# A three-stage attention and gated feed-forward kernel on eight cores: denominators in mid-unit, GpSimd's work redistributed, one weight load held back

## The chip, the cores and the metric

One Trainium2 chip, eight cores, one launch. Each core computes 512 rows of the output by itself; no core waits for another. The metric is the device time of the slowest core in microseconds. The engines are named as the profile names them: PE (TensorE), DVE (VectorE), ACT (ScalarE), POOL (GpSimd) and SP (SyncE, which here only issues DMAs).

## What is computed

The reference, cut to what matters:

```python
x = x + tanh(g_xattn) * attention(layernorm(x), ctx, ctx, mask)      # 16 heads of width 32
x = x + tanh(g_ffn) * ffn(layernorm(x))
# attention: q, k, v = x @ W.T + b; softmax(q k / sqrt(32) - 10000 (1 - mask)) v
# ffn: logits = (x @ m1) @ m2 + mb, shape (32, 64); one unit of 64 is chosen in each of 32 groups by argmax;
#      relu(x @ w1) at the chosen units alone, times w2, + b2
```

x has 4 x 1024 rows of 512, the context 4 x 2048 rows of 512. A core has 512 query rows and all 2048 context rows of its batch. Most products are made in two float16 parts, high and low (three matmuls in place of one float32 product, `pair_product`, lines 145 to 147).

## The kernel before

It runs in three stages that follow each other on every engine: `project`, `attend` and `ffn`. Each is written as one program for each engine, in order, and the engines meet only at semaphores.

**project** makes K, Q and V. `STEPS` is the order of its work: four K steps for context chunk 0, four T steps (x, normalized, is transposed by PE, line 598), four Q steps (line 630), then V and K steps for all chunks. SP loads in the order of its program: k and chunk 0 in halves, x, q, v, the mask spread over the partitions, the gates, chunk 1, and so on; `load("q")` waits for the low part of k, `load("v")` for that of chunk 0. A loaded float32 tensor is split: ACT copies the high part (line 427, one instruction for each half), then DVE or POOL subtracts it for the low part (POOL line 377 for q and v). ACT also takes every finished bank out of PSUM (`leave`: line 448 for K, 454 for T, 452 for Q). ACT's order before the change is: k and chunk 0, the square root of the norm, both halves of q, then `leave` for K, K, K, K, T, T, T, T, then v, then the Q steps. PE's queries (line 630) need both high halves of q and the T steps' high parts; its first V step needs both low halves of v. Beside this w1 and w2 are loaded, split and written to memory in 16 pieces (ACT line 463, POOL line 395), to be loaded again later.

**attend** runs over 32 units, eight for each of four groups of four heads. A unit has eight scores (PE line 1004, four matmuls each, into a ring of three banks, four in the last group), each followed by an exponential on ACT (line 907). In the first 23 units PE also makes six or seven slots for each unit: scores of later groups, of which DVE takes the maximum (line 940), in a ring of two banks. `values(u - 1, half)` (line 1061) comes at score 2 and at score 6 of unit u. Two units make a quad, sixteen in all. The sums over the keys: POOL adds the four blocks of probabilities of a quad for three of the four heads, two of four in the last group (lines 858, 863, 868, one instruction each), DVE adds the rest (line 958), and `denominators(quad)` multiplies both into bank 7 (line 1067, six or eight matmuls). It stands at the end of every odd unit from 3 on, for the quad before. POOL has other work between quads: bv scaled by the gate (line 872, behind quad 2), that product added to the four blocks of x (line 877, behind quads 3, 5, 7 and 9), the low part of m1 (line 880, behind quad 8). At the end come the last values and sums; ACT copies the low half of the last group's output and then the denominators (line 928) out of PSUM.

**ffn** runs over 16 items (four blocks of 128 rows, four column blocks each). Ahead of it PE turns the denominators and the heads (lines 1458, 1467), DVE makes the first block of rows and its norm (lines 1308 to 1342). An item on PE is `first` (12 matmuls with w1), `logits` of the item after, and `second` (12 matmuls with w2) of the item three before. DVE, for item u: `activations(u)` (line 1404, one PSUM and one SBUF input), then `mask(u + 1)`: a maximum (line 1389), a comparison (line 1391), a running count (line 1397, `tensor_tensor_scan`, both inputs in SBUF); then `low(u)` (line 1364, both inputs in SBUF). ACT writes the high part, `high(u)` (line 1257), between activations and low. SP transposes the pair by DMA. Between items 3 and 11 DVE also makes the rows of the blocks two and three: `scaled_heads` (line 1308), `residual` (line 1313, both inputs in SBUF), `statistics`, `norm` (lines 1334 to 1342), `xT_lo` (line 1346). PE turns the rows of a block at line 1478 when `norm` is done, and its `controller` product waits for `xT_lo`. POOL scales b2 (line 1224) and adds it to each block (line 1230).

The order of DVE within an item, as it is written:

```python
            activations(u)
            ...
            if u + 1 < ITEMS:
                mask(u + 1)
            ...
            if 0 < u < LAST:
                low(u)
```

## Time and profile before

| | us |
| --- | --- |
| median of 3 runs, slowest core | 412.36 |
| lowest and highest of them | 410.44, 413.23 |
| the profiled execution, slowest core | 411.5 |
| its span, from first to last instruction (core 7) | 409.7 |
| spans of its eight cores | 404.5 to 409.7 |
| busy in the span: PE, DVE, ACT, POOL | 385.0, 331.7, 212.0, 247.8 |

The profile is of one execution, and 1.8 us of its time lie around the span. A row of the timeline is: start, duration, engine, line, operation, output and inputs with their shapes, how many instructions are merged in it, and in square brackets how long the engine stood idle ahead of it and who ended that. A busy PE is not a PE at its peak, since the ends of its matmuls are modelled and overlap.

### The profile page before, as it was taken

How to read it: one execution, taken by the hardware profiler on the slowest of the kernel's cores; microseconds unless marked ns; L12 is line 12 of the kernel's file. 1: busy time of each engine (PE TensorE's matmuls, PEld its weight loads, DVE VectorE, ACT ScalarE, POOL GpSimd, SP SyncE). 2: the span in 40 equal slices, each digit the busy share in tenths (PEclk: the TensorE clock that was granted, in tenths of full speed). 3: DMA queues.
4: the chain of work that ended last, by engine and by line, in shares of the span. 5: the costliest groups of instructions: out<-in, count | busy, mean ns of one | idle time of the engine just before them, and what ended most of it. 6: DMA issues, size and time to landing. Idle time of an engine off the chain costs nothing.

```text
span 409.7 us, 8369 instructions; the slowest of 8 cores (404.5 to 409.7 us)
## 1 busy us (share of the span) xinstructions
PE 385.0 (94%) x3327; PEld 160.4 (39%) x3327; DVE 331.7 (81%) x652; ACT 212.0 (52%) x370; POOL 247.8 (60%) x125
## 2 busy tenths in 40 slices
PE   0979999999999999999999999999989997999996
PEld 0434343343333333333333333333364443545443
DVE  1754899899989999999999999667669999696751
ACT  3274254644446777777878777999931111111100
POOL 1062477999755999999999999999940100101010
PEclk9989999999999999999999999999999999999999
DMA  7999999999995730230006000360001141322230
GB/s 198 266 267 227 242 179 289 268 301 296 324 317 208 223 114 2 94 113 2 4 2 207 2 2 2 92 205 17 17 11 26 27 78 30 72 54 51 53 77 26
DMA packets 41271, 51.06 MB, mean 125 GB/s; under 512 B 20096, under 2 KB 29968, under 8 KB 40976
## 3 DMA queue, kind: packets, MB, share of 16 engines
q1 hardware_dynamic: 36624, 33.75, 31.4%
q0 software_dynamic: 4608, 16.78, 13.3%
q8 instruction: 26, 0.43, 0.4%
q14 instruction: 13, 0.11, 0.1%
HBM read 29.11 MB, written 9.44 MB: 94 GB/s over the span
## 4 chain that ended last, share of the span: by engine, by line
PE 59%; DVE 24%; POOL 6%; issue 5%; ACT 3%; DMA 2%; SPq 0%; POOLq 0%; ACTq 0%; DVEq 0%
PE banks L1004 11%; PE banks L145 11%; PE banks L147 10%; PE banks L146 10%; DVE maxima L940 9%; PE banks L1061 6%; PE banks L679 3%; DVE banks L958 3%; POOL arena L858 2%; PE banks L630 2%; PE banks L1067 2%; DVE arena L1397 2%; DMA arena<-in_ctxT 2%; POOL arena L863 2%; PE banks L648 2%
## 5 line engine op out<-in xcount | busy, mean ns | idle before, releaser
L907 ACT ACTIVATE arena<-banks 128x512 f32<-128x512 f32 x256 | 134.8, 618 | 30.9 <-PE banks L1004 29.3
L940 DVE TENSOR_REDUCE maxima<-banks 128x1 f32<-128x512 f32 x144 | 92.8, 685 | 9.1 <-PE banks L1004 9.1
L1004 PE MATMUL banks<-Q_stack,K_stack 98*32 98x512 f16 x1024 | 98.4, 381 | 0.6
L521 DVE CUSTOM_DVE_ANT_0 banks<-banks,arena 128x512 f32<-128x512 f32 x112 | 73.8, 718 | 5.9 <-PE banks L679 5.8
L1061 PE MATMUL banks<-arena,V 128*32 128x512 f32 x512 | 71.6, 594 | 0.7 <-ACT arena L893 0.7
L1004 PE MATMUL banks<-K_stack,Q_stack 97*32 97x512 f16 x576 | 65.4, 383 | 2.9 <-DVE maxima L940 2.2
L1230 POOL TENSOR_TENSOR V<-V,arena 128x512 f32<-128x512 f32 x4 | 5.1, 1267 | 92.4 <-PE banks L147 92.4
L958 DVE TENSOR_TENSOR banks<-banks,arena 128x512 f32<-128x512 f32 (+1 forms) x59 | 48.2, 818 | 10.0 <-ACT arena L907 9.8
L1004 PEld LDWEIGHTS banks<-Q_stack,K_stack 98*32 98x32 f16 x1024 | 31.6, 95 | 57.2 <-ACT arena L907 37.3
L858 POOL TENSOR_TENSOR arena<-arena 128x1536 f32<-128x1536 f32 (+1 forms) x16 | 51.2, 3199 | 3.6 <-ACT arena L907 3.4
L863 POOL TENSOR_TENSOR arena<-arena 128x1536 f32<-128x1536 f32 (+1 forms) x16 | 51.2, 3200 | 2.3
L868 POOL TENSOR_TENSOR arena<-arena 128x1536 f32<-128x1536 f32 (+1 forms) x15 | 49.6, 3306 | 2.2
L145 PE MATMUL banks<-arena 128*128 128x512 f16 x120 | 45.8, 382 | 0.0
L146 PE MATMUL banks<-arena 128*128 128x512 f16 x120 | 45.5, 379 | 0.0
L147 PE MATMUL banks<-arena 128*128 128x512 f16 x120 | 45.5, 379 | 0.0
L1257 ACT ACTIVATE arena<-arena 128x512 f16<-128x512 f32 x15 | 9.5, 631 | 65.8 <-DVE arena L1404 65.8
L377 POOL TENSOR_TENSOR arena<-arena 128x1024 f16<-128x1024 f32 x10 | 21.2, 2149 | 36.7 <-DVE arena L547 19.3
L395 POOL TENSOR_TENSOR arena<-arena 128x1024 f16<-128x1024 f32 x16 | 34.9, 2179 | 8.3 <-ACT arena L463 8.0
L1004 PEld LDWEIGHTS banks<-K_stack,Q_stack 97*32 97x32 f16 x576 | 17.3, 95 | 36.6 <-DVE maxima L940 20.3
L145 PE MATMUL banks<-K_stack,arena 128*128 128x512 f16 (+1 forms) x80 | 27.0, 347 | 2.0 <-DVE K_stack L1346 1.7
L147 PE MATMUL banks<-K_stack,arena 128*128 128x512 f16 (+1 forms) x80 | 27.1, 347 | 0.0
L146 PE MATMUL banks<-K_stack,arena 128*128 128x512 f16 (+1 forms) x80 | 27.1, 347 | 0.0
(141 smaller groups left out, 533.3 us busy)
## 6 DMA issues: line engine op xcount, KB each, us to landing
arena<-in_w POOLq DMA_DIRECT2D x16, 512.0 KB, 10.4
w_spilled<-arena POOLq DMA_DIRECT2D x16, 512.0 KB, 8.3
K_stack<-w_spilled SPq DMA_DIRECT2D x6, 1024.0 KB, 6.9
arena<-in_ctxT SPq DMA_DIRECT2D x8, 512.0 KB, 8.1
K_stack<-arena SPq DMA_DIRECT2D x32, 128.0 KB, 7.7
K_stack<-V SPq DMA_DIRECT2D x16, 128.0 KB, 6.4
arena<-w_spilled SPq DMA_DIRECT2D x2, 1024.0 KB, 11.0
arena<-in_WkT SPq DMA_DIRECT2D x2, 512.0 KB, 6.4
```

The source lines that it names most:

```text
L145: pe.matmul(out, lh, rh, start=start and k == tiles[0], stop=False)
L146: pe.matmul(out, lh, rl, start=False, stop=False)
L147: last = pe.matmul(out, ll, rh, start=False, stop=stop and k == tiles[-1])
L521: dve.tensor_tensor_reduce(out=bank, in0=bank, in1=mask_b[:, c * N:(c + 1) * N], scale=1.0, scalar=LOWEST, op0=ALU.add, op1=ALU.max, accum ...
L858: pool.tensor_tensor(total[:, 0:own], probs[0, 0][:, 0:own], probs[0, 1][:, 0:own], ALU.add).then_inc(pool_summed, 1)
L863: pool.tensor_tensor(total[:, 0:own], total[:, 0:own], probs[1, 0][:, 0:own], ALU.add).then_inc(pool_summed, 1)
L868: pool.tensor_tensor(total[:, 0:own], total[:, 0:own], probs[1, 1][:, 0:own], ALU.add).then_inc(pool_summed, 1)
L907: act.activation(probs[u % 2, jj][:, h, :], banks[:, score_bank(SCORES * u + q), :], ACT.Exp).then_inc(exp_done, 1)
L940: dve.tensor_reduce(maxima[:, g, column:column + 1], bank, AX_X, ALU.max).then_inc(slot_free, 1)
L958: dve.tensor_tensor(total, total, terms, ALU.add).then_inc(dve_summed, 1)
L1004: last = pe.matmul(bank[at:at + W], left(slice(at, at + W)), right, start=True, stop=True)
L1061: last = pe.matmul(banks[h * W:(h + 1) * W, O_BANK, :], V[:, 2 * p + jj, g * P + h * W:g * P + (h + 1) * W], probs[u % 2, jj][:, h, :], st ...
```

## The change

SP waits for both halves of q ahead of the load of v. ACT splits q in two parts, after the first and the second K step's `leave`. In attend `denominators` moves from the end of odd units to behind score 4; POOL loses the scaling of bv (to ACT, in unit 10) and adds it to two blocks of x behind quads 12 and 13; the other two blocks follow on POOL in ffn (`residual_bias`), and DVE waits for them. At the end of attend the last sums come ahead of the last values, and ACT copies both results in two pieces. In ffn the low part moves from DVE to POOL: ACT writes the rectified float32 values back in a second instruction, POOL subtracts. The diff, cut to its core:

```diff
@@ project, sync @@
         sp.wait_ge(split_lo["c0"], 2)
+
+        for half in range(2):
+            wait_loaded(sp, "q", half)
         load("v")
         sp.dma_start(mask_spread, mask[0:CC, :].rearrange("c n -> (c n)").partition_broadcast(P)).then_inc(spread_loaded, 16)
@@ project, scalar @@
         norm_root(act, 0, small, sqrt_done, ln_step)
-        split("q")
         act.wait_ge(consts_loaded, 16 * 2)
         for n, (kind, c, at) in enumerate(STEPS):
             leave(n)
+            if (kind, c) == ("K", 0) and at < 2:
+                split("q", [at])
@@ attend, constants @@
-    SHARE_AT, VALUES_AT = (2, 5), 2
+    SHARE_AT, VALUES_AT, DEN_AT = (2, 5), 2, HG
...
-    RESIDUAL_AT = (3, 5, 7, 9)
+
+    RESIDUAL_AT = (QUADS - QUADS_OF, QUADS - QUADS_OF + 1)
...
-    BIAS_HI, BIAS_LO = 0, W
+    BIAS_HI, BIAS_LO, BIAS_AT = 0, W, 10
@@ attend, gpsimd @@
-            if quad == RESIDUAL_AT[0] - 1:
-                pool.wait_ge(bv_loaded, 16)
-                pool.tensor_scalar(bv_f[:], bv_f[:], gate[:, 1, 0:1], None, ALU.mult).then_inc(bv_scaled, 1)
             if quad in RESIDUAL_AT:
@@ attend, scalar @@
-        def copy_o(g):
+        def copy_o(g, pieces=(slice(0, N),)):
             act.wait_ge(pv_done, 2 * PAIRS * (g + 1))
-            act.activation(heads[:, g, :], banks[:, O_BANK, :], ACT.Copy).then_inc(o_copied, 1)
+            for cols in pieces:
+                act.activation(heads[:, g, cols], banks[:, O_BANK, cols], ACT.Copy).then_inc(o_copied, 1)
+
+        def copy_den(cols):
+            act.wait_ge(den_done, QUADS + 1)
+            act.activation(den[:, cols], banks[:, DEN_BANK, cols], ACT.Copy).then_inc(den_copied, 1)
...
+            if u == BIAS_AT:
+                act.wait_ge(bv_loaded, 16)
+                act.activation(bv_f[:], bv_f[:], ACT.Copy, scale=gate[:, 1, 0:1]).then_inc(bv_scaled, 1)
...
-        copy_o(GROUPS - 1)
-
-        act.wait_ge(den_done, QUADS + 1)
-        act.activation(den[:], banks[:, DEN_BANK, :], ACT.Copy).then_inc(den_copied, 1)
+
+        copy_den(slice(0, P))
+        copy_o(GROUPS - 1, (slice(0, P), slice(P, N)))
+        copy_den(slice(P, N))
@@ attend, tensor @@
+                if q == DEN_AT and u % 2 and u > 1:
+                    denominators(u // 2 - 1)
                 if q % HG == VALUES_AT and u > 0:
                     values(u - 1, q // HG)
-
-            if u % 2 and u > 1:
-                denominators(u // 2 - 1)
         values(UNITS - 1, 0)
         denominators(QUADS - 1)
+        pe.wait_ge(exp_done, SCORES * UNITS)
+        sum_keys(GROUPS - 1, probs[1, 1], range(HG), False, True).then_inc(den_done, 1)
         values(UNITS - 1, 1)
 
-        sum_keys(GROUPS - 1, probs[1, 1], range(HG), False, True).then_inc(den_done, 1)
@@ ffn, constants @@
-    HEADS_BANK = [PREP_BANK, 4] + [PREP_BANK] * (ST - 2)
+    HEADS_BANK = [MID_BANK + 1, 4] + [PREP_BANK] * (ST - 2)
@@ ffn, gpsimd @@
-        pool.wait_ge(m2_ready, 2)
-        pool.wait_ge(b2_loaded, 16)
-        pool.tensor_scalar(b2_g[:], b2_f[:], gate[:, 1, 1:2], None, ALU.mult).then_inc(b2_ready, 1)
-        pool.wait_ge(b2_ready, 1)
-        for s in range(ST):
-
+        def low(u):
+
+            pool.wait_ge(relu_done, u + 1)
+            if u > 0:
+                pool.wait_ge(low_done, u)
+            pool.tensor_tensor(act_pair[:, u % 2, 1], act_f[:, u % 2, :], act_pair[:, u % 2, 0], ALU.subtract).then_inc(low_done, 1)
+
+        def bias(s, lows):
+            pool.wait_ge(low_done, lows)
             pool.wait_ge(w2_done, QT * s + 1)
             pool.wait_ge(ln_step, STEPS * (s + 1))
             pool.tensor_tensor(x1[:, s, :], x1[:, s, :], b2_g[:], ALU.add).then_inc(biased, 1)
+            pool.wait_ge(biased, s + 1)
+
+        def residual_bias(s):
+            rows = x_f[:, s, :]
+            pool.tensor_tensor(rows, rows, before["bv_f"][:], ALU.add).then_inc(x_ready, 1)
+            pool.wait_ge(x_ready, s - 1)
+
+
+        pool.wait_ge(m2_ready, 2)
+        for u in range(LAST):
+            low(u)
+            if u == 0:
+                pool.wait_ge(low_done, 1)
+                pool.wait_ge(b2_loaded, 16)
+                pool.tensor_scalar(b2_g[:], b2_f[:], gate[:, 1, 1:2], None, ALU.mult).then_inc(b2_ready, 1)
+                pool.wait_ge(b2_ready, 1)
+            if u in (1, 2):
+                pool.wait_ge(low_done, u + 1)
+                residual_bias(u + 1)
+            if u > 0 and u % QT == 0:
+                bias(u // QT - 1, u + 1)
+        bias(ST - 1, LAST)
@@ ffn, scalar, high(u) @@
             act.activation(act_pair[:, u % 2, 0], act_f[:, u % 2, :], ACT.Relu).then_inc(high_done, 1)
+            act.wait_ge(high_done, u + 1)
+            act.activation(act_f[:, u % 2, :], act_f[:, u % 2, :], ACT.Relu).then_inc(relu_done, 1)
@@ ffn, vector @@
             dve.wait_ge(heads_left, s + 1)
+            if s > 1:
+                dve.wait_ge(x_ready, s - 1)
...
-        def low(u):
-
-            dve.wait_ge(high_done, u + 1)
-            dve.scalar_tensor_tensor(act_pair[:, u % 2, 1], act_f[:, u % 2, :], 0.0, act_pair[:, u % 2, 0],
-                                     ALU.max, ALU.subtract).then_inc(low_done, 1)
...
+            if u >= 2:
+                dve.wait_ge(low_done, u - 1)
             dve.scalar_tensor_tensor(act_f[:, u % 2, :], count[:, u % 2, :], 1.0, banks[:, MID_BANK + u % MIDS, :],
...
-                low(u)
                 norm(1)
...
-            if 0 < u < LAST:
-                low(u)
@@ ffn, tensor @@
         pe.wait_ge(before["den_copied"], 1)
+        turn_den(0)
         pe.wait_ge(before["o_copied"], GROUPS)
-        turn_den(0)
         turn_heads(0)
+        pe.wait_ge(before["o_copied"], GROUPS + 1)
+        pe.wait_ge(before["den_copied"], 2)
```

## Rows read from the trace of the kernel before

**Rows 1.** The spans and mean clocks of all cores, three of eight.

```profile
core 0: 406.5 us, clock 0.998
core 3: 407.5 us, clock 0.999
core 7: 409.7 us, clock 0.995
```

**Rows 2.** Timeline of ACT, core 7, 14 to 42 us.

```profile
21.87 1.06 ACT L427 ACTIVATE arena<-arena 128x1024 f16<-128x1024 f32 x1 [2.18 <-DMA arena<-in_WqT]
22.84 2.41 ACT L448 ACTIVATE arena<-banks,bk_f 128x512 f16<-128x512 f32 x4
25.12 2.08 ACT L454 ACTIVATE arena<-banks 128x512 f16<-128x512 f32 x4
```

**Rows 3.** Timeline of PE, core 7, 14 to 42 us.

```profile
21.73 1.91 PE L598 MATMUL banks<-ident,arena 128*128 128x128 f32 x16
25.88 12.75 PE L630 MATMUL banks<-arena 128*128 128x512 f16 x48 [2.24 <-ACT arena L454]
```

**Rows 4.** Timelines of ACT and PE, core 0, 14 to 42 us.

```profile
23.44 2.07 ACT L454 ACTIVATE arena<-banks 128x512 f16<-128x512 f32 x4
...
24.19 11.26 PE L630 MATMUL banks<-arena 128*128 128x512 f16 x48 [0.97 <-ACT arena L454]
```

**Rows 5.** Windows, core 7: engines busy, granted clock, DMA share, GB/s.

```profile
28.00:30.00 2.00, 2.00 (x6) 0.76 (x5) 0.66 (x2) 1.09 (x2) 1.78 (x1) 0.50 0.96 322
```

**Rows 6.** SP's timeline and the page's DMA issues (KB each, us to landing), core 7.

```profile
14.84 0.88 SPq L314 DMA_DIRECT2D arena<-in_WvT  x2
...
arena<-in_WvT SPq DMA_DIRECT2D x2, 512.0 KB, 8.8
```

**Rows 7.** Waits of core 3, 34 to 126 us: total, times, longest.

```profile
ACT arena L463 <- DMA arena<-in_w: 12.7, 7, 4.1
```

**Rows 8.** Waits of core 7, 127 to 262 us: total, times, longest.

```profile
DVE maxima L940 <- PE banks L1004: 9.1, 12, 0.8
```

**Rows 9.** Timeline of POOL, core 7, attend.

```profile
245.59 1.29 POOL L877 TENSOR_TENSOR arena<-arena 128x512 f32<-128x512 f32 x1
...
264.76 3.47 POOL L868 TENSOR_TENSOR arena<-arena 128x1536 f32<-128x1536 f32 x1
...
280.63 3.19 POOL L868 TENSOR_TENSOR arena<-arena 128x1024 f32<-128x1024 f32 x1
```

**Rows 10.** Timeline of ACT, core 7, the last group of attend.

```profile
268.31 2.07 ACT L907 ACTIVATE arena<-banks 128x512 f32<-128x512 f32 x4 [0.56 <-POOL arena L868]
270.65 7.96 ACT L907 ACTIVATE arena<-banks 128x512 f32<-128x512 f32 x16 [0.28 <-POOL arena L858]
278.90 7.96 ACT L907 ACTIVATE arena<-banks 128x512 f32<-128x512 f32 x16 [0.29 <-PE banks L1004]
...
299.11 0.60 ACT L928 ACTIVATE arena<-banks 128x512 f32<-128x512 f32 x1 [0.26 <-PE banks L1067]
```

**Rows 11.** Timeline of PE, core 7, 336 to 360 us: its waits.

```profile
343.22 0.63 PE L1478 MATMUL banks<-ident,V 128*128 128x128 f32 x4 [1.16 <-DVE V L1342]
348.15 0.23 PE L145 MATMUL banks<-K_stack,arena 128*128 128x128 f16 x1 [1.72 <-DVE K_stack L1346]
```

**Rows 12.** Timeline of DVE, core 7, attend's last group and ffn.

```profile
267.49 0.78 DVE L989 TENSOR_TENSOR mb_h<-mb_f,mb_h 128x16 f16<-128x16 f32 x1
...
279.91 1.67 DVE L992 CAST Q_stack<-Q_stack 64x2048 f16<-64x2048 f32 x1
...
337.93 0.69 DVE L1404 SCALAR_TENSOR_TENSOR arena<-arena,banks 128x512 f32<-128x512 f32 x1
...
339.98 1.22 DVE L1397 TENSOR_TENSOR_SCAN arena<-arena 128x512 f32<-128x512 f32 x1
341.12 0.67 DVE L1364 SCALAR_TENSOR_TENSOR arena<-arena 128x512 f16<-128x512 f32 x1
```

**Rows 13.** Timeline of ACT, core 7, ffn.

```profile
338.65 0.63 ACT L1257 ACTIVATE arena<-arena 128x512 f16<-128x512 f32 x1 [6.21 <-DVE arena L1404]
```

More of the change, by code:

```diff
@@ L1090, in tensor @@
                         slot(n)
+                if q == DEN_AT and u % 2 and u > 1:
+                    denominators(u // 2 - 1)
                 if q % HG == VALUES_AT and u > 0:
                     values(u - 1, q // HG)
-            if u % 2 and u > 1:
-                denominators(u // 2 - 1)
         values(UNITS - 1, 0)
         denominators(QUADS - 1)
+        pe.wait_ge(exp_done, SCORES * UNITS)
+        sum_keys(GROUPS - 1, probs[1, 1], range(HG), False, True).then_inc(den_done, 1)
         values(UNITS - 1, 1)
-        sum_keys(GROUPS - 1, probs[1, 1], range(HG), False, True).then_inc(den_done, 1)
     return Stage(sync, gpsimd, scalar, vector, tensor, {
-        "den_done": den_done, "sums": QUADS + 1, "den_copied": den_copied, "o_copied": o_copied, "w_loaded": w_loaded,
+        "bv_f": bv_f, "bv_scaled": bv_scaled, "x_loaded": x_loaded, "den_done": den_done, "sums": QUADS + 1, "den_copied": den_copied, "o_copied": o_copied, "w_loaded": w_loaded,
         "pv_done": pv_done, "values": 2 * UNITS, "pool_summed": pool_summed, "pool_sums": 3 * QUADS - 1, "sum_copied": sum_copied})
@@ L1185, in ffn @@
     high_done = sem("high_done")
+    relu_done = sem("relu_done")
+    x_ready = sem("x_ready")
     low_done = sem("low_done")
```

## The prediction, made before the change was run

> **What bounds the kernel now.** I read the spans of all cores first, then the timelines of the engines around each place that the diff touches, the waits, and the windows for the clock. The spans say that the slowest core is not like the others: core 7 needs 409.7 us, core 0, which stands for four more within a microsecond, 406.5, and core 3 407.5 [rows 1]. The time is core 7's, so a gain in every core and a gain in the slowest alone are different terms here.
>
> Where core 7 loses is seen at its start. Its second half of q lands late, and ACT, which takes q ahead of the K and T steps, stands idle 2.18 us for it with finished K banks waiting [rows 2]. PE then waits 2.24 us for the T steps' high parts, and the granted clock falls to 0.50, the lower level of 1.2 GHz, at 28 to 30 us [rows 3, 5]. Its 48 query matmuls take 12.75 us; core 0, idle 0.97 us at the same place, needs 11.26 [rows 3, 4]. The queries end at 38.6 us on core 7 and at 35.45 on core 0. That is the 3.2 us between their spans, and all later stages are shifted by it. Core 3 loses its microsecond otherwise: ACT waits for pieces of w1 and w2, 12.7 us in seven waits, up to 4.1 [rows 7].
>
> In attend PE, DVE and POOL are all nearly full. DVE starves once for each quad behind the denominators, 0.8 us, 9.1 in all [rows 8]. POOL works without a gap: a sum is 3.47 us, so a quad is 10.4 and with the gaps between about 10.7, in a stage where twelve quads take some 133 us (11.1 each), and its other work makes it late. At the change to the last group ACT waits 0.56 and 0.28 us for it [rows 9, 10]. There ACT is the bound, with 0.29 us lost for PE in each of two later quads [rows 10]. In the first half of ffn DVE is behind, and PE waits 1.16 us for the norm of block 2 and 1.72 for the low part of its rows [rows 11].
>
> **The start.** The new order on ACT is K, half of q, K, half of q, K, K, four T: four times 0.60, twice 1.06 and 2.08 us, 6.6 in all [rows 2]. Core 7's ACT is free at about 18.4 (21.87 less 2.18, less 1.06 for the first half, less its own short wait). The banks of K are no limit: PE begins the transposes at 21.73, when the fourth is made, and the four groups of six matmuls ahead of that take 1.3 us each, so that they are full at 18.0, 19.3, 20.5 and 21.8 [rows 3]. The T parts are then ready at 25.0 in place of 27.2. On core 0 a T chain that ended at 25.5 was followed by the end of the queries 9.94 us later [rows 4]; that gives 34.9: 0.55 us gained on core 0, and 3.7 on core 7, where the idle time ahead of the clock's fall goes too. This needs the second half of q by 20.6. It landed at 21.87 while v's load, issued at 14.84, shared the queues with it [rows 2, 6]. Holding v back should bring it forward by one to two microseconds. Without that, core 7's chain still ends at 26.2, and 1.0 us is gained there, with or without the clock's 1.5.
>
> What the wait moves back: behind it on SP stand v, the mask, the gates and, if q were very late, chunk 1. v goes out at about 20 in place of 14.84 and lands 8.8 us after its issue [rows 6], at 29; the copy (1.06) and POOL's low half bring it to about 32.5, and PE's first V step stands at 34.9. So the wait costs nothing, with some 2 us of cover. For core 3's own loss nothing changes.
>
> The Trainium skill has a rule against this part ("TensorE: Matmul & The Clock Gate", "Part 4: PE-mode transpose"): a transpose does not count as busy for the clock gate in the way a matmul does. By it the 1.91 us of transposes in front of the queries would be idle time, and every core could lose the clock here. The trace speaks against it: on core 0 1.9 us of transposes and 0.97 idle were followed by 48 matmuls in 11.26 us, at full rate. The lower level would add the 1.5 us between 12.75 and 11.26, and I leave that to a rival.
>
> **Attend.** Denominators in mid-unit: the number of matmuls is the same. In units with six slots the gap between two slots is den, two scores, a slot, as before, since neither score 0 nor score 4 has a slot; only in units with seven has score 4 one, and DVE gets 0.4 us more work ahead of the gap. Odd units with seven are 5, 11 and 17 of those that have denominators. So of the 9.1 us of [rows 8] I give back 0.5 to 1.2, and take 0.5. Bounds: 4.5 gained, as POOL's 10.7 for a quad lies only 0.4 below the 11.1 of a quad now; 2 lost, if PE waits for POOL at its new place, 2.7 us earlier. It should not, since POOL loses five instructions, 1.29 us each or a little more, ahead of the last group [rows 9], and would be some 6 us less late. The scaling of bv costs ACT 0.6 once, where it has room.
>
> The last group: the two waits for POOL go (0.84), and the gaps of 0.29 for PE as well, as the four-deep ring now has three scores between the two large blocks of PE in place of two (0.6) [rows 10]. 1.4 gained. The two additions of 1.29 behind quads 12 and 13 fit: a quad is then 8.9 us on POOL against 8.25 on ACT, twice, and later 7.6.
>
> The end of attend: the copy of 512 columns at 299.11 takes 0.60 [rows 10], and the heads wait for it and then for the first denominators' turn. With 128 columns, and that turn made beforehand, I take half of 0.60 and 0.25: 0.55 gained, between 0 and 0.85. The rest of the copies and 32 warming transposes end just as the first block's norm comes; 0.5 is kept.
>
> **ffn.** DVE loses `low`, 0.6 us of start-to-start for each item, 3.5 up to the norm of block 2 [rows 12]. If that were all, PE's waits of 1.16 and 1.72 would go: 2.9 gained. But POOL's subtraction reads two SBUF tensors, and the trace shows what that does to DVE. DVE's L989, 16 columns wide with two SBUF inputs, takes 0.78 us from 267.49, and ends at 268.27, just behind POOL's sum, which runs from 264.76 to 268.23 [rows 9, 12]. The same happens the other way round: POOL's sum at 280.63 takes 3.19 us, where two thirds of 3.47 are 2.3, and DVE's cast runs until 281.58 [rows 9, 12]. So one blocks the other for the whole instruction. DVE's maxima and additions, which have an input in PSUM, run beside POOL's sums all through attend, and the list of waits has none for POOL there. In ffn those with two SBUF inputs are the count (1.22), the residual and parts of the norm.
>
> Place of the subtraction: DVE's activations start at 337.93, ACT's high part at 338.65 and takes 0.63, a second one of the same kind follows: 339.95, and POOL could start at about 340.03. DVE's count starts at 339.98 [rows 12, 13]. DVE is ahead by 0.05 us; then POOL waits 1.2 us for it and runs while DVE does the next activations, which costs nothing. I take this. What collides then: the norms of blocks 1 and 2 with the subtraction (1.0 each), residual 2 (0.6), and the longer queue of POOL (two additions to x, one of b2, 1.29 each) with one count each (0.6 each), in all 4.4 against 3.5 saved. Also PE waits new, 0.9, at the turn of block 1, whose norm is made in item 0. I end at 0.6 lost up to 348 us; later PE has no gap now and DVE has slack of 1 to 2 us. Bounds: 2.9 gained without collisions, 3 lost if POOL comes first each time (1.2 on each count, less the collisions that it saves). The value lies nearer the loss since both rows of [rows 12] show the hold.
>
> **Sum.** Each core: 0.55 + 0.5 + 1.4 + 0.5 - 0.6 = 2.35 gained. Core 7 has 3.15 more: 409.7 - 5.5 = 404.2. Core 3 keeps its loss and becomes the slowest: 407.5 - 2.35 = 405.15. With the 1.8 around the span 407.0 us. The profiled execution is 0.9 below the median of the runs shown; I don't add that, since it is the excess of a slow core, which the change shrinks.
>
> **Rivals.**
> - *Nothing collides in ffn*: POOL's subtraction never meets DVE. For it: DVE's next activations, with an input in PSUM, leave a place for it. Against: L989. 3.5 better: 403.5.
> - *POOL comes first*: the 0.05 us falls the other way and each count is held. For it: ACT's second instruction may be shorter. 2.4 worse: 409.4.
> - *The wait does not do what it says*: q is as late on some core as now, and the clock falls (by the skill's rule on every core). For it: x and chunk 0 are ahead of q too. Core 7 gains only 1.8 from the later terms: 409.7 - 1.8 + 1.8 = 409.7.
> - *v comes too late*, the side that is slower: PE's first V step waits for v's low part, and the clock falls as it did behind 2.24 us. It decides from a landing 2 us later than mine, and other loads were up to 4.1 late [rows 7]. At 4.1: 2.1 of wait and 1.5 to 2 of clock, and as the mask and chunk 1 behind it are as late, another 1 to 2; 407.0 + 5.5 = 412.5. Against: v has the queues nearly to itself.
>
> **How the numbers follow.** The sum as worked out 0.38 (407.0; its own range 405 to 409), no collision 0.26, POOL first 0.16, the start's excess stays 0.13, v late 0.07. The range reaches to 402.0, for 403.5 with a better attend, and to 411.0. Against the median of 412.36, 1% is 4.1 us, about what a measurement tells from no change: below 408.2 lie most of the first case, all of the second and little of the third: 0.62 faster, 0.34 within, 0.04 slower.
>
> **What would show it.** Right: the T chain on ACT ends at about 25 us on all cores and the spans differ by less; ACT has no wait for POOL in the last group; DVE's counts are 1.22 us and POOL's subtractions in ffn start with the end of a count and some last 2.4; PE waits for DVE at 317 and at 343. Wrong: counts of 2 us or more (POOL first), a PE gap ahead of the first V step (v late), DVE's 0.8 us behind the denominators gone in all quads, or a quad at 10.7 us.

## The result, and the profile after

After the change the slowest core takes 409.11 us, the median of 20 executions, against 410.70 for the kernel before on the same chip, also over 20. The ratio is 0.9955 (95% interval 0.9937 to 0.9974): 1.8 us faster, where 1.3% (5.4 us) was forecast. The ratio leaves out the few executions of either kernel (455.11 and 453.07 us, say) in which a whole die runs slow, so its 1.8 us is a little more than the 1.6 between the medians. The 412.36 that the forecast was set against was the median of only three executions; against 410.70 the same 407.0 would be 3.7 us. Half a percent is clear of the noise, but less than the 1% that the prediction called faster.

The spans of three cores of the profiled execution (409.16 us), as in [rows 1]:

```profile
core 1: 407.1 us, clock 0.997
core 3: 406.9 us, clock 0.995
core 4: 404.3 us, clock 1.000
```

Most cores are at 404 to 405 in place of 406, but some core is still 2 to 3 us behind the others. Both facts have to be explained, and the stages tell them apart. The table gives times between marks that are read from a profile: the first or last start, to 0.1 us, of the instructions of a line (a slot is a matmul group at line 1004 on 97 rows). Behind the first slot they agree from core to core to 0.3 us here, and to 0.1 behind the last.

| us | before | after | gained | forecast |
| --- | --- | --- | --- | --- |
| first T transpose to last query (median core) | 12.7 | 12.6 | 0.1 | 0.55 |
| last query to first slot of attend (median core) | 89.8 | 90.4 | -0.6 | 0 |
| first to last slot (groups 0 to 2) | 127.4 | 125.4 | 2.0 | 0.5 |
| last slot to last exponential (last group) | 38.8 | 39.8 | -1.0 | 1.4 |
| last exponential to first turn of rows | 11.3 | 11.0 | 0.3 | 0.5 |
| first to last turn of rows (ffn) | 63.9 | 63.8 | 0.1 | -0.6 |
| last turn of rows to the end | 40.2 | 40.1 | 0.1 | 0 |

What lies ahead of the first transpose is not in the table, and it counts for the slowest core. Core 1 begins its transposes at 23.49 us, where the median core does at 21.8, and its second row is 91.2 in place of 90.4: less 0.3 that it gains in the slots, that makes its 2.2 us above the median core. The forecast had no term for the first of these.

```profile
23.49 2.27 PE L602 MATMUL banks<-ident,arena 128*128 128x128 f32 x16
```

The start of core 4 on PE, ACT and SP, for [rows 2 to 4, 6]:

```profile
21.68 1.91 PE L602 MATMUL banks<-ident,arena 128*128 128x128 f32 x16
23.42 11.03 PE L634 MATMUL banks<-arena 128*128 128x512 f16 x48
```

```profile
18.64 1.05 ACT L430 ACTIVATE arena<-arena 128x1024 f16<-128x1024 f32 x1
...
22.46 2.05 ACT L457 ACTIVATE arena<-banks 128x512 f16<-128x512 f32 x4
```

```profile
19.53 0.88 SPq L314 DMA_DIRECT2D arena<-in_WvT  x2
...
23.62 1.23 SPq L314 DMA_DIRECT2D arena<-in_ctxT  x2
```

The queries follow the transposes without a gap: the T chain on ACT ends at 24.5, as forecast, and v goes out at 19.53 (20 forecast). The Trainium skill ("TensorE: Matmul & The Clock Gate", "Part 4: PE-mode transpose") says that a transpose doesn't count as PE-busy in the same way. The prediction's rival took from it a fall of the clock behind these 1.91 us; there is none on this core, whose granted clock is 1.00 from 22 to 34 us.

The last group and the end on core 4: ACT, then POOL, then PE. Compare [rows 9, 10].

```profile
281.77 7.50 ACT L915 ACTIVATE arena<-banks 128x512 f32<-128x512 f32 x15 [0.39 <-POOL arena L864]
289.48 0.60 ACT L915 ACTIVATE arena<-banks 128x512 f32<-128x512 f32 x1 [0.21 <-PE banks L1015]
```

```profile
268.63 1.29 POOL L880 TENSOR_TENSOR arena<-arena 128x512 f32<-128x512 f32 x1
...
274.94 3.18 POOL L874 TENSOR_TENSOR arena<-arena 128x1024 f32<-128x1024 f32 x1
278.08 1.27 POOL L880 TENSOR_TENSOR arena<-arena 128x512 f32<-128x512 f32 x1
...
289.21 2.36 POOL L869 TENSOR_TENSOR arena<-arena 128x1024 f32<-128x1024 f32 x1
```

```profile
291.62 1.92 PE L1078 MATMUL banks<-arena 128*32 128x512 f32 x16 [1.34 <-POOL arena L869]
...
300.40 0.63 PE L1511 MATMUL banks<-ident,V 128*128 128x128 f32 x4
```

POOL has no gap from 250.60 to 291.57, with both additions in it, and PE then stands 1.34 us for its last sum. So attend ends with POOL, not with ACT. The starved time of DVE for core 4 from 127 to 262 us, to set against [rows 8]:

```profile
DVE maxima L951 <- PE banks L1015: 7.0, 11, 0.8
```

In ffn, DVE, POOL and PE of core 4:

```profile
310.13 0.90 DVE L1376 SCALAR_TENSOR_TENSOR f_small<-f_small 128x1 f32<-128x1 f32 x1
...
317.51 1.23 DVE L1431 TENSOR_TENSOR_SCAN arena<-arena 128x512 f32<-128x512 f32 x1
...
321.33 2.02 DVE L1431 TENSOR_TENSOR_SCAN arena<-arena 128x512 f32<-128x512 f32 x1
```

```profile
309.86 1.16 POOL L1238 TENSOR_TENSOR arena<-arena 128x512 f16<-128x512 f32 x1 [14.07 <-ACT arena L1295]
...
317.61 2.08 POOL L1238 TENSOR_TENSOR arena<-arena 128x512 f16<-128x512 f32 x1 [4.76 <-issue]
...
321.11 1.16 POOL L1238 TENSOR_TENSOR arena<-arena 128x512 f16<-128x512 f32 x1
```

```profile
312.53 0.63 PE L1511 MATMUL banks<-ident,V 128*128 128x128 f32 x4 [0.81 <-DVE V L1382]
313.77 0.39 PE L1532 MATMUL banks<-K_stack,arena 128*128 128x512 f16 x1 [0.61 <-DVE arena L1425]
...
338.55 0.63 PE L1511 MATMUL banks<-ident,V 128*128 128x128 f32 x4 [0.62 <-DVE V L1382]
342.88 0.23 PE L145 MATMUL banks<-K_stack,arena 128*128 128x128 f16 x1 [1.12 <-DVE K_stack L1386]
```

POOL's subtraction takes 1.16 us alone and 2.08 where it starts 0.1 behind the count and waits for it; an operation of the norm on one column takes 0.90 in place of 0.22, and one count 2.02, where POOL was first.

### The profile page after: what moved, and what is told of

It is laid out like the page before. It is cut to its first block, busy times and chain, and to the rows that moved or that the text cites. A ratio compares the mean times of both kernels' runs of the same rounds, so it can differ in the third digit from the quotient of the medians.

```text
span 407.1 us, 8403 instructions; the slowest of 8 cores (404.1 to 407.1 us)
## 1 busy us (share of the span) xinstructions
PE 384.4 (94%) x3327; PEld 162.9 (40%) x3327; DVE 326.7 (80%) x637; ACT 222.7 (55%) x388; POOL 275.9 (68%) x139
## 4 chain that ended last, share of the span: by engine, by line
PE 56%; DVE 19%; SPq 8%; POOL 6%; ACT 4%; DMA 3%; issue 3%; DVEq 0%; ACTq 0%; POOLq 0%
PE banks L1015 16%; PE banks L1072 8%; PE banks L145 8%; SPq L325 7%; PE banks L147 7%; PE banks L146 7%; DVE maxima L951 4%; DVE banks L525 3%; POOL arena L864 2%; DVE arena L1431 2%; ACT arena L915 2%; PE banks L1078 2%; PE banks L634 2%; PE banks L652 2%; DMA arena<-in_ctxT 2%
## 5 line engine op out<-in xcount | busy, mean ns | idle before, releaser
L1015 PE MATMUL banks<-Q_stack,K_stack 98*32 98x512 f16 x1024 | 101.8, 381 | 2.3 <-DMA Q_stack<-shift 1.6
L1238 POOL TENSOR_TENSOR arena<-arena 128x512 f16<-128x512 f32 x15 | 27.8, 1853 | 55.2 <-ACT arena L1295 41.9
L1015 PEld LDWEIGHTS banks<-Q_stack,K_stack 98*32 98x32 f16 x1024 | 32.5, 95 | 58.5 <-ACT arena L915 40.7
## 6 DMA issues: line engine op xcount, KB each, us to landing
arena<-in_w POOLq DMA_DIRECT2D x16, 512.0 KB, 10.9
arena<-in_ctxT SPq DMA_DIRECT2D x8, 512.0 KB, 10.2
arena<-w_spilled SPq DMA_DIRECT2D x2, 1024.0 KB, 12.6
```

The costliest lines, as they stand in the source:

```text
L1015: last = pe.matmul(bank[at:at + W], left(slice(at, at + W)), right, start=True, stop=True)
```

## The experiments

Fifteen kernels were run, each the kernel before or after with the edit shown. Each ran beside the kernel before on its chip, whose median stands in brackets.

**The start.** The two edits alone, then each without the other, and at the end the best version with and without the hold.

```diff
 # the kernel before, with
+        for half in range(2):
+            wait_loaded(sp, "q", half)
         load("v")
...
-        split("q")
...
+            if (kind, c) == ("K", 0) and at < 2:
+                split("q", [at])
```

> The kernel before with the start's two edits alone (SP waits for both halves of q ahead of v; ACT splits q behind the first two K steps). Theory A, my prediction's: each core's queries end 0.55 us earlier and no core has a late start, so the slowest core of a run comes down by more than a typical core: spans of 403.5 to 406 on all cores, a median 2 to 4 us under before. Theory B, from the profile after: the queries come earlier, since T start to last query start was 12.4 to 13.1 us there against 12.4 to 13.8 (16.6 on core 7) before, but v, the mask and chunk 1 come later, and the stretch from the last query to the first slot of attend grows from 89.7 to 90.2 to as much as 91.2 on some cores; the two cancel, and the median is within 1 us of before. From the first slot of attend on nothing differs: 127.4, 38.8, 11.3, 63.9 us for the stages.

410.10 us (410.73), ratio 0.9991 (0.9962 to 1.002). On all eight cores transposes and queries took 12.4 to 12.7 us. The next stretch was 90.6 and 91.1 on two cores and 89.8 or 90.2 on the others; one core lost 0.9 us in the slots instead. In time theory B holds: within a microsecond of before, and the 2 us of theory A lie outside the interval. The growth that B expected is seen on a few cores only.

```diff
 # the kernel after, without
-        for half in range(2):
-            wait_loaded(sp, "q", half)
```

> The kernel after without SP's wait for q ahead of v; ACT's new order of q stays. If the hold is what keeps the second half of q early (prediction): some core waits again for q on ACT, its T start to last query start is above 14 us, and the median is 0.5 to 3 us above after. If the hold only moves the loss from the queries to the V steps (rival): last query to first slot of attend goes back to 89.7 to 90.2 on all cores against 89.8 to 91.2, queries end no later than in after on most cores, and the median is equal to after or up to 1 us under it.

409.08 us (410.73), ratio 0.9955 (0.9931 to 0.9979), the same ratio as after. But it showed something that neither theory had: the queries took 14.3 to 14.6 us on all four cores of one die and 12.5 to 13.0 on the other. PE of core 0 and the windows of cores 0, 2 and 6:

```profile
23.55 12.88 PE L631 MATMUL banks<-arena 128*128 128x512 f16 x48
```

```profile
24.00:34.00 10.00, 9.98 (x39) 4.04 (x39) 2.37 (x4) 2.96 (x4) 5.76 (x3) 0.81 0.95 210
...
36.00:50.00 14.00, 14.00 (x72) 5.54 (x70) 12.65 (x35) 5.56 (x9) 5.52 (x4) 1.00 1.07 262
...
24.00:34.00 10.00, 10.00 (x40) 3.97 (x39) 2.38 (x4) 2.96 (x5) 5.80 (x3) 0.81 0.92 221
...
24.00:34.00 10.00, 10.00 (x47) 4.37 (x46) 2.92 (x5) 4.02 (x6) 4.57 (x3) 0.98 0.92 179
...
20.00:24.00 4.00, 4.00 (x25) 2.89 (x23) 3.66 (x8) 3.60 (x7) 3.87 (x2) 0.81 0.87 273
```

(The last line is core 6 again, four microseconds earlier.) The granted clock is 0.81 on the whole die of cores 0 to 3 until about 36 us, with PE busy throughout. Core 6 on the other die was at 0.81 too from 20 to 24 us, but came back to 0.98 for the next ten. In the executions of the kernel before on this chip the median core of a die that falls so has 408.2 us, of another 406.55. One die does so in 19 of 20 executions of the kernel before, and the slowest core is one with such a low mean clock in 17 of the 20. This, not a late load of q, is what mostly sets its slowest core. The Trainium skill ("TensorE: Matmul & The Clock Gate", "Part 1: The HAM clock gate (the "warmup" mystery)") describes a peak-current limiter that takes a whole die to 13/16 of its clock and holds it while the load lasts. The trace agrees in size (0.81) and, in this run, in its reach, all four cores of a die. It differs in the duration: here it ends near 36 us with PE as busy as before, and the measurement decides. That it is this limiter no run here shows.

```diff
 # the kernel before, with
+        for half in range(2):
+            wait_loaded(sp, "q", half)
         load("v")
```

> The kernel before with SP's wait for q ahead of v alone, ACT's order as before. In all runs so far without the hold about half of the cores (228 of 448) have a granted clock under 0.9945, mostly all four cores of one die together, with it 90 of 464. Theory H (the hold does that, not ACT's order): at most a third of the cores here are under 0.9945, and a die falls as a whole in at most one run in five; the median is 0 to 1 us under before. Rival (the order of ACT's work, or both, does it): about half, as before.

410.48 us (410.50), ratio 1.0003 (0.9974 to 1.0032). Theory H couldn't be tried by it: this chip doesn't show such falls in either kernel (1 core of 128 in the kernel before, 1 of 72 here). Over the three chips that do, 343 of 672 cores without the hold have a clock under 0.9945, and 81 of 368 with it. These sums mix kernels that differ in more than the hold. ACT's order isn't what does it: without the hold it is 79 of 160 cores in the kernel before and 51 of 96 with the new order on the same chip, and 19 of 96 there with new order and hold, mostly two cores of a die at a time. On another chip (the next two runs) it is 24 of 48 without and 20 of 48 with the hold, most of them whole dies, which is no clear difference. Without those falls the hold alone brings nothing.

```diff
 # the kernel after, with (the first without the hold, the second with it)
-    RESIDUAL_AT = (QUADS - QUADS_OF, QUADS - QUADS_OF + 1)
+    RESIDUAL_AT = (3, 5)
...
-    BIAS_HI, BIAS_LO, BIAS_AT = 0, W, 10
+    BIAS_HI, BIAS_LO, BIAS_AT = 0, W, 6
...
-                if q == DEN_AT and u % 2 and u > 1:
+                if q == DEN_AT and u % 2 and 1 < u < 3 * UNITS // 4:
                     denominators(u // 2 - 1)
...
+                if q == SCORES - 1 and u % 2 and u > 3 * UNITS // 4:
+                    denominators(u // 2 - 1)
```

> The run with both (early additions, denominators of the last group at unit ends) without SP's hold of v. Theory H (the hold takes away falls of the clock over a whole die and is worth something on the slowest core): slower than the repeated run with the hold by 0.3 to 1.0 us, with more cores under a clock of 0.9945, unless this chip shows no such falls in the kernel before either. Rival (what the hold saves it gives back in the V steps, the mask and chunk 1): the two medians agree within 0.3 us.

> The run with both once more, on the chip of the run without the hold: 407.1 us median if the first one (six executions) told it rightly, 3.3 to 3.8 us under the kernel before. If the six were a lucky draw, with no late core among them, it is nearer to the 409.0 of the run with the early additions alone, whose typical core had the same span.

407.62 without and 408.00 with the hold (410.94 both), ratios 0.9923 (0.9893 to 0.9953) and 0.9915 (0.9884 to 0.9947). The medians are 0.38 apart, against the 0.3 of the rival, and the ratios put them the other way round: six executions of each tell no difference, so theory H's gain of 0.3 to 1.0 isn't seen. Core 3 of the second shows what a late context chunk costs: ACT, PE and SP.

```profile
54.01 1.06 ACT L430 ACTIVATE arena<-arena 128x1024 f16<-128x1024 f32 x1 [2.51 <-DMA arena<-in_ctxT]
```

```profile
58.60 0.39 PE L683 MATMUL banks<-arena 32*128 32x512 f16 x3 [3.49 <-DVE maxima L525]
```

```profile
37.23 2.19 SPq L314 DMA_DIRECT2D arena<-in_ctxT  x4
```

Chunks 1 to 3 came so late that ACT waited four times for their halves, 7.8 us in all; the half at 54.01 belongs to chunks 2 and 3, issued at 37.23. PE stood 3.49 us behind that, its clock had a mean of 0.83 from 60 to 70, and the core ended at 409.3 where the others of its die had 402.7 to 403.5. Over all profiles: with the hold (72 cores) the stretch to the last query takes 12.74 us and the next 90.46 on average, without it (64 cores) 13.52 and 89.93. So 0.8 is brought and 0.5 lost, but most of the 0.8 is the clock, as the two groups have unequal shares of fallen dies: with the new order and a mean clock of 0.9945 or more the queries take 12.50 (56 cores) and 12.64 (6 cores, without the hold). In the pair of runs that differs in the hold alone they take 13.50 in both, and the next stretch 91.1 with and 89.7 without it (90.3 and 89.7 by the median core). The second stretch is 91.0 or more on 13 of 72 cores with the hold and on 3 of 64 without, and 92.7 or more on four, all with it; that the hold makes the chunks late is likely from this, but no run moves them by themselves. A stretch to the last query of over 15 us comes on 4 of 64 cores without the hold and on none with it. All four have ACT's old order, so which of the two edits removes it stays open: with the new order and no hold (16 cores) ACT waits for q once, 1.15 us.

**The denominators and POOL's relief**, each alone in the kernel before:

```diff
 # denominators alone
+                if q == DEN_AT and u % 2 and u > 1:
+                    denominators(u // 2 - 1)
...
-            if u % 2 and u > 1:
-                denominators(u // 2 - 1)
```

> The kernel before with the denominators in mid-unit alone, POOL's work as before. First to last slot of attend is 127.4 us before and 125.5 after, where I had forecast 0.5 gained. Theory P (POOL's relief brings the gain): it stays at 126.9 or more here, since POOL is still late and PE may wait for it 2.7 us earlier. Theory D (the new place itself brings it): 125.4 to 125.9, and DVE's waits of 0.8 us behind the denominators are gone or short. Last slot to last exponential is 38.8 before, 39.8 after: with theory X (the additions behind quads 12 and 13 are what costs the last group) it is 37.4 to 38.8 here, with theory Y (the new place costs it, with a PE gap of 0.2 us on ACT in each quad of the last group) 39.3 or more.

```diff
 # relief alone
-    RESIDUAL_AT = (3, 5, 7, 9)
+    RESIDUAL_AT = (QUADS - QUADS_OF, QUADS - QUADS_OF + 1)
...
-                pool.tensor_scalar(bv_f[:], bv_f[:], gate[:, 1, 0:1], None, ALU.mult).then_inc(bv_scaled, 1)
...
+                act.activation(bv_f[:], bv_f[:], ACT.Copy, scale=gate[:, 1, 0:1]).then_inc(bv_scaled, 1)
...
+        for s in (2, 3):
+            rows = x_f[:, s, :]
+            pool.tensor_tensor(rows, rows, before["bv_f"][:], ALU.add).then_inc(x_ready, 1)
```

> The kernel before with POOL's relief alone: bv is scaled on ACT in unit 10, two additions to x come behind quads 12 and 13, the other two in ffn; denominators stay at the ends of units. Theory P: first to last slot of attend falls from 127.4 to about 125.5; theory D: it stays at 127.0 to 127.4. Last group: theory X says that it is longer than 38.8, up to 39.8; theory Y says 38.0 to 38.8, as the 0.84 us of waits for POOL at the change of group go or shrink. In ffn the two additions run while DVE makes the first blocks: up to 0.6 us added to 63.9, or nothing.

In time they took 410.59 and 412.55 us (410.73), one execution each. The stages say more:

| us | slots | last group | to first rows | sum |
| --- | --- | --- | --- | --- |
| before | 127.4 | 38.8 | 11.3 | 177.5 |
| denominators alone | 126.3 | 41.1 | 10.8 | 178.2 |
| relief alone | 127.4 | 39.3 | 12.3 | 179.0 |
| end of attend alone | 127.4 | 38.8 | 10.8 | 177.0 |
| all three (after) | 125.4 | 39.8 | 11.0 | 176.2 |

Neither P nor D holds alone: the relief gives nothing without the new place, and the new place 1.1 of the 2.0, because ACT then waits for a late POOL (2.1 us, three times, in groups 0 to 2). Each alone is a loss, 0.7 and 1.5 us, and with the end's 0.5 they'd add to 1.7 lost; together they gain 1.3. In the relief alone ACT meets the price of the two additions in one wait, and PE a longer one at the end (1.10, where core 0 of the kernel before has 0.36). Core 6, ACT, PE and DVE:

```profile
284.96 7.95 ACT L904 ACTIVATE arena<-banks 128x512 f32<-128x512 f32 x16 [1.32 <-POOL arena L858]
```

```profile
294.80 1.06 PE L1067 MATMUL banks<-arena 128*32 128x512 f32 x8 [1.10 <-POOL arena L863]
```

```profile
302.79 0.55 DVE L1343 SCALAR_TENSOR_TENSOR f_small<-f_small 128x1 f32<-128x1 f32 x1
```

The last line is an operation of the first norm that takes 0.22 in the kernel before. Here the two additions of ffn stand ahead of that norm, elsewhere than in after, so about 0.3 of this kernel's 1.5 is due to that place and isn't in after.

X holds for the additions (1.32 for ACT, less the 0.84 of [rows 10] that are gone: 0.5 lost). Y holds too: with the denominators alone the last group has five gaps of 0.21 for PE's banks besides POOL's waits.

```diff
 # the kernel after, with
-    RESIDUAL_AT = (QUADS - QUADS_OF, QUADS - QUADS_OF + 1)
+    RESIDUAL_AT = (3, 5)
-    BIAS_HI, BIAS_LO, BIAS_AT = 0, W, 10
+    BIAS_HI, BIAS_LO, BIAS_AT = 0, W, 6
```

> The kernel after with the two additions to x behind quads 3 and 5 in place of 12 and 13 (bv is scaled in unit 6). Theory X (POOL's chain ends attend, and the additions lie in it): in the kernels so far PE begins the turn of the first rows 9.4 to 9.7 us (before) or 8.8 us (after) behind the end of POOL's last sum, whichever engine was last otherwise. Without 2.6 us of additions POOL is held by ACT's last exponentials alone; in the run with the denominators alone its last sum ended 0.75 us behind the last exponential. So last slot to last exponential falls from 39.8 to about 39.4 (ACT's 0.39 us wait for POOL goes), last exponential to first rows from 11.0 to about 9.6: 1.7 us gained there, less what the additions cost in the first three groups, 0 to 0.5. Rival Y (the additions fitted, as I had forecast): nothing changes by more than 0.3 us in either stretch.

Last group 39.2, to the first rows 10.2, slots 125.4: 1.4 us gained against after on the median core (1.7 was expected). POOL now waits for ACT in the last group, on core 4:

```profile
285.40 2.39 POOL L864 TENSOR_TENSOR arena<-arena 128x1024 f32<-128x1024 f32 x1 [0.58 <-ACT arena L915]
287.94 2.37 POOL L869 TENSOR_TENSOR arena<-arena 128x1024 f32<-128x1024 f32 x1
```

X is shown: the additions behind quads 12 and 13 cost 1.4 us. The time was 409.01 (410.97), ratio 0.9941 (0.9915 to 0.9967), not clearly better than after; in 9 of its 12 executions a core was over 2 us above its die.

> As the run with the early additions, and the denominators of the last group's units stand at the ends of odd units again, as before; in groups 0 to 2 they stay in mid-unit. Theory Z (in the last group the place behind score 4 costs ACT a gap in each quad, and the old place less): last slot to last exponential is 38.0, the 38.8 of before less its 0.84 us of waits for POOL; POOL then becomes the bound, without its additions 2.5 us earlier than after, and last slot to first rows is about 48.3 against 50.8 after. The slots stay at 125.4. Rival: the gaps belong to the ring and come at either place; last slot to last exponential is 39.4 as in the run with the early additions alone, and the two runs are equal.

(Its diff stands above, with the hold.) 407.14 (410.97), ratio 0.9895 (0.9864 to 0.9926), over six executions. Last group 38.6, to the first rows 10.7: 49.3 against 49.4 with the early additions alone, so the rival holds for the stages. The lower time was in part a good draw of late cores, as the repetition with 408.00 shows; the two are 0.85 and 1.05% under the kernel before, where after is 0.45% under it. That is the version to keep.

```diff
 # the same, with the denominators of the last unit in mid-unit
+    LATE = (3 * UNITS // 4, UNITS - 1)
...
+                if q == DEN_AT and u % 2 and u > 1 and not LATE[0] <= u < LATE[1]:
...
+                if q == SCORES - 1 and u % 2 and LATE[0] <= u < LATE[1]:
```

> As the run with both (early additions, denominators of the last group at the ends of odd units), but in the last unit the denominators stand in mid-unit. Early additions alone gave last slot to last exponential 39.2 and from there 10.2 to the first rows, both together 38.6 and 10.7: 49.4 and 49.3. If each place is good where it was better (three gaps of the ring less, and no denominators in front of the last values), it is 38.6 to 38.8 and 10.2: 48.9 in all, a typical core of 403.0. If POOL's last sum bounds the end, which starts with the last unit but one's exponentials and takes 4.9 us in two parts, the total is 49.3 again.

39.1 and 10.2: 49.3 again, 407.02 (410.50), ratio 0.9916 (0.9895 to 0.9936). The second case of the expectation holds: what bounds the end is POOL's last sum, which can't begin before the exponentials of the last unit but one. PE waits for it at either place of the denominators (0.37 us on core 1 of the run before), here on core 0:

```profile
290.19 1.92 PE L1079 MATMUL banks<-arena 128*32 128x512 f32 x16 [0.60 <-POOL arena L870]
```

```diff
 # the relief alone, with bv scaled on POOL again
-                act.activation(bv_f[:], bv_f[:], ACT.Copy, scale=gate[:, 1, 0:1]).then_inc(bv_scaled, 1)
...
+                pool.tensor_scalar(bv_f[:], bv_f[:], gate[:, 1, 0:1], None, ALU.mult).then_inc(bv_scaled, 1)
```

> The run with POOL's relief alone, but bv is scaled by POOL behind quad 2 as before. The time of an execution less the span of its slowest core is 1.8 us in the kernel before, in the runs with the start alone, the denominators alone, the end alone and the low part alone, and 2.1 us in after and in all runs with the relief. If ACT's scaling of bv makes the 0.3 us, it is 1.8 here; if the additions' move into ffn makes it, 2.1. The stages are as in the relief alone: 127.4, 39.3, 12.3 us.

413.27 (410.94), ratio 1.005 (1.0027 to 1.0073). Stages 127.4, 39.3, 12.4; the time outside the span is 2.2 us over seven executions against 1.8 for the kernel before. So it isn't ACT's scaling; it comes with the two additions in ffn, and why is open.

**The end of attend**, alone in the kernel before:

```diff
+        copy_den(slice(0, P))
+        copy_o(GROUPS - 1, (slice(0, P), slice(P, N)))
+        copy_den(slice(P, N))
```

> The kernel before with the end of attend alone (last sums ahead of last values, copies in two pieces, heads of block 0 in another bank). Last exponential to first rows is 11.3 before. The prediction's 0.5 makes it 10.8, and PE's first rows come 8.8 us behind the end of POOL's last sum in place of 9.4. Rival: the heads wait for DVE or POOL in any case, and it stays at 11.1 to 11.3.

10.8 to 10.9 in place of 11.3, everything else as before: 0.5, as forecast. One execution, 410.24 us (410.97).

**ffn.** The low part back on DVE in the kernel after; the low part alone on POOL in the kernel before; and the kernel after with the collisions taken out.

```diff
 # the kernel after, low part on DVE
-            act.activation(act_f[:, u % 2, :], act_f[:, u % 2, :], ACT.Relu).then_inc(relu_done, 1)
...
+            if 0 < u < LAST:
+                low(u)
```

> The kernel after with the low part on DVE again, without ACT's second rectified copy; POOL keeps the additions to x and b2. The stretch from the first rows to the last rows is 63.9 before and 63.7 to 63.8 after. Prediction's theory (collisions cost 4.4, relief saves 3.5, a new wait of 0.9 at block 1): 63.3, so the low part on POOL is worth minus 0.6. Rival 1 (collisions and relief cancel): 63.9, and PE waits 1.2 us for block 2's norm and 1.7 for its low part again. Rival 2 (relief outweighs and the two additions on POOL cost now): above 64.2.

409.23 (410.97), ratio 0.9961 (0.9935 to 0.9986). Rows 63.9: rival 1. But 11.8 to the first rows, 0.9 more than after: POOL's additions to x now come right behind its other work and meet the first norm. DVE of core 0:

```profile
296.31 0.89 DVE L1331 SCALAR_TENSOR_TENSOR V<-V,gate,arena 128x512 f32<-128x512 f32 x1
...
298.45 0.45 DVE L1344 SCALAR_TENSOR_TENSOR f_small<-f_small 128x1 f32<-128x1 f32 x1
...
299.53 0.73 DVE L1354 SCALAR_TENSOR_TENSOR f_small<-f_small 128x1 f32<-128x1 f32 x1
```

These three take 0.75, 0.22 and 0.22 where POOL doesn't read beside them: 0.88 us.

```diff
 # the kernel before, low part on POOL
-            if 0 < u < LAST:
-                low(u)
...
+            pool.tensor_tensor(act_pair[:, u % 2, 1], act_f[:, u % 2, :], act_pair[:, u % 2, 0], ALU.subtract).then_inc(low_done, 1)
```

> The kernel before with the low part on POOL alone (ACT's second rectified copy, POOL's subtraction, b2 scaled behind the first low part); the additions to x stay in attend. Rows 63.9 before. The run with the low part back on DVE had 63.9 against 63.8, and last exponential to first rows 11.8 against 10.9, since POOL's two additions to x there met the first norm. So here: rows 63.7 to 63.8, last exponential to first rows 11.0 (0.2 to 0.3 less than before, as b2's scaling goes behind the first low part), rest 40.1: 0.4 us gained in all. By the prediction it is 0.6 lost, or 0.2 without the additions' collisions.

Rows 63.6, the rest 40.1: 0.4 gained in the profile of one execution; 409.53 us (410.50).

```diff
 # the kernel after; from item 2 on 16 of the 512 columns of the low part are computed
+            cols = slice(0, 512 if u < 2 else 16)
+            pool.tensor_tensor(act_pair[:, u % 2, 1, cols], act_f[:, u % 2, cols], act_pair[:, u % 2, 0, cols], ALU.subtract).then_inc(low_done, 1)
```

> The kernel after; from item 2 on POOL subtracts 16 of 512 columns for the low part and leaves the rest out, so that the low parts in the output's products are stale. DVE and POOL can hardly meet there any more. The stretch of the rows (first to last turn) is 63.7 to 63.8 in after and 63.9 with the low part on DVE. Prediction's theory (the collisions eat what DVE's relief gives; without them it would be up to 2.9 shorter): 60.9 to 62.5, with DVE's counts all at 1.22 us. Rival (DVE's relief was never worth more than a few tenths, since PE is busy in this stretch and its waits move to another place): 63.3 to 63.8 here as well.

Rows 62.7, and all of DVE's counts 1.22 or 1.23. That is between the two: without the collisions from item 2 on DVE's relief is worth 1.2 us (63.9 to 62.7), a third of the 3.5 that I had counted and under the 2.9 of my bound, and these collisions take 1.1 of it. The edit leaves items 0 and 1 whole, so the collision with block 1's norm is still there, and PE's 0.81 and 0.61 at block 1 stay; PE's wait for the low part of block 2's rows is 0.88. One execution, 406.89 us (410.50).

## Why the prediction was wrong, by its own steps

**The base failed first.** I took core 7 of one execution for the time's owner, 3.15 us behind a late half of q, and credited its removal. Core 7's delay was read rightly, and it is gone with the two edits of the start (none in 72 cores). But it was one way of several in which some core is late: a die at clock 0.81, a late context chunk, a late first transpose. Each execution draws its slowest core from 8, and the median of 20 was 410.7 before and 409.1 after. The median core of a die that doesn't fall as a whole went from 406.55 to 405.05, 1.5 us and not 2.35. The slowest core's distance to it went from 2.3 to 1.7 us, where the sum left 1.0 (405.15 less 404.15). These two and 0.3 outside the span make up 1.9 of the 2.1 us between 407.0 and 409.11. Two rivals came nearer in number. "POOL comes first", 409.4, was nearest, by luck: its counts of 2 us came once and not each time. "The start's excess stays", 409.7, was half right in its mechanism: some core is as late as before, but q was early and something else was late.

**The start.** The chain on ACT ended at the forecast time, and cover for v was there on core 4. The term was 0.1 in place of 0.55 on the median core: I had worked it out on core 0, which took 13.8 us for transposes and queries where the median core took 12.7, and no core of any profile took less than 12.4. "The wait costs nothing" isn't borne out: the V and K steps take 0.5 more on average with it. The context chunks are late there on some cores; how much of that is the wait's doing is open, as said above.

**Groups 0 to 2.** 2.0 in place of 0.5. I took 0.5 to 1.2 of DVE's 9.1 us of starved time [rows 8] to go; 2.1 went (7.0 after), which is all of the gain. I valued the relief of POOL and the new place apart, where each needs the other: the starved time is 9.0 with the relief alone and 7.8 with the new place alone.

**The last group.** 1.4 gained was forecast, 1.0 lost measured. The step that failed is "the two additions fit". I compared a quad on POOL (8.9 us) with a quad on ACT (8.25) from an even start. But POOL has to fall no further behind until its last sum, and it ended 1.34 us late for PE. Moving the two additions to groups 0 to 2 gave 1.4 us back. The gaps of 0.29 didn't go either, but became more gaps of 0.21.

**The end of attend.** 0.5 by the edit itself, shown alone. In after 0.3 is left, as POOL is late.

**ffn.** -0.6 forecast, +0.1 measured with the additions, 0.3 to 0.4 for the low part alone. The mechanism is shown: DVE's count is first by 0.1 us in most items, POOL waits 0.9 without harm, one count is 2.02, the norm has its 0.90, and PE's 0.81 at block 1 was forecast as 0.9. Both sizes were too large, 3.5 saved against 1.2 and 4.4 of collisions against 1.1 (from item 2 on), and they nearly cancelled in the forecast as in the chip, which is luck. Nor does the -0.6 follow from its own terms: 3.5 less 4.4 is -0.9, and the 0.9 for PE at block 1 comes on top. The Trainium skill words the mechanism ("SBUF — State Buffer", "Who interferes with whom"): the two engines share a port pair that the first to start holds for its whole instruction. The trace agrees: 2.08 us is 0.92 beyond the 1.16 of the subtraction alone.

**Outside the span** I took 1.8; it is 2.1 or more in every version whose additions to x partly stand in ffn. That 0.3 of the gain was missed.

## What to carry to other kernels

Where the metric is the slowest of many cores, read the spans of many executions before crediting the repair of one core's delay; a transfer that is held back for one consumer may move its lateness to the next, so look at what is loaded behind it. Two edits that relieve different sides of one tight stage aren't additive: try them together. Work given to the engine with a few free tenths per round should go where a whole chain behind it has slack, not into the last rounds, where that engine's end is the stage's end.

## What was not expected of the hardware

- A die falls to a granted clock of 0.81 for some 14 us of the start while its PEs are busy, and is back at 1.00 with the same load; 48 matmuls then take 12.88 us in place of 11.03. Three of the four chips of the experiments did so in the kernel before, with one die in 55 of 56 executions, the fourth in none of 16. With v's load held back it was rarer on one chip (19 of 96 cores against 51 of 96) and hardly on another (20 of 48 against 24 of 48); why isn't known.
- A one-column operation of DVE with two SBUF inputs takes 0.90 us in place of 0.22 when POOL's 128x512 subtraction started first.
- The time outside the span grew from 1.8 to 2.1 us with two additions moved on POOL from attend to ffn.
